# Two-layer decoder on eight cores: first weights on one queue, convolution pieces and gating redistributed, GpSimd's rests moved round the router

**Trace summary.** One profiled execution on the slowest core, in us unless ns is written; L12 is line 12 of the kernel. 1 busy time (PEld: TensorE's weight loads), 2 busy tenths in 40 slices (PEclk: granted clock), 3 DMA queues, 4 the chain that ended last, 5 costly groups with the idle time before them and its releaser, 6 DMA issues.

```text
span 157.7 us, 2687 instructions; the slowest of 8 cores (152.9 to 157.7 us)
## 1 busy us (share of the span) xinstructions
PE 142.0 (90%) x1067; PEld 124.9 (79%) x1067; DVE 72.4 (46%) x181; ACT 65.1 (41%) x130; POOL 38.5 (24%) x37
## 2 busy tenths in 40 slices
PE   7679999999887978699999999997998999999990
PEld 7579999999777965699999997854677575899980
DVE  1001233413427484845773223469955854435513
ACT  3010615150467406669622243547983000932700
POOL 0000069602902985344000000069000510000000
PEclk9999999999999999689999999999999999999998
DMA  4899999999999999999999950000000000000000
GB/s 96 184 336 344 307 305 290 331 340 324 375 336 304 315 326 326 344 364 358 320 344 326 333 213 19 4 0 0 0 4 0 4 2 0 0 4 0 0 0 33
DMA packets 6459, 29.61 MB, mean 188 GB/s; under 512 B 688, under 2 KB 1968, under 8 KB 5296
## 3 DMA queue, kind: packets, MB, share of 16 engines
q1 hardware_dynamic: 5888, 28.80, 55.6%
q10 hardware_dynamic: 560, 0.66, 1.7%
HBM read 29.32 MB, written 0.13 MB: 187 GB/s over the span
## 4 chain that ended last, share of the span: by engine, by line
PE 60%; DMA 25%; DVE 5%; ACT 4%; SPq 3%; issue 1%; DVEq 0%
DMA ring<-w_moe 20%; PE bank L863 8%; PE bank L1046 7%; DMA ring<-w_attn 5%; PE bank L1007 4%; PE bank L1011 4%; PE bank L1014 4%; PE bank L1188 4%; PE bank L1238 3%; PE bank L1235 3%; PE bank L936 3%; PE bank L1104 3%; SPq L303 2%; PE bank L1244 2%; PE bank L1029 2%; PE bank L1096 1%
## 5 line engine op out<-in xcount | busy, mean ns | idle before, releaser
L863 PE MATMUL bank<-xT,ring 128*128 128x128 f32 x192 | 26.2, 298 | 2.4 <-DMA ring<-w_attn 2.4
L863 PEld LDWEIGHTS bank<-xT,ring 128*128 128x128 f32 x192 | 25.1, 212 | 3.1 <-DMA ring<-w_attn 3.0
L446 ACT ACT_TABLE_LOAD x10 | 12.8, 1283 | 2.4 <-issue 2.2
L717 DVE SCALAR_TENSOR_TENSOR work<-bank,rw,work 128x96 f32<-128x96 f32 x32 | 7.9, 310 | 12.3 <-PE bank L1014 12.3
L1046 PE MATMUL bank<-down,work 128*128 128x256 f32 x48 | 11.5, 379 | 0.0
L627 DVE COPY work<-bank 128x512 f32<-128x512 f32 x4 | 2.8, 692 | 17.7 <-PE bank L863 17.7
L936 PE MATMUL bank<-cst 128*128 128x256 f32 x40 | 10.1, 382 | 0.0
L334 POOL TENSOR_TENSOR conv<-cT 128x256 f32<-128x256 f32 x8 | 4.6, 612 | 20.8 <-DMA cT<-ctx_t 20.8
L1046 PEld LDWEIGHTS bank<-down,work 128*128 128x128 f32 x48 | 8.6, 190 | 0.9
L356 POOL TENSOR_TENSOR moe_lo<-ring,in_conv 128x1536 fp32r<-128x1536 f32 x2 | 6.9, 3458 | 7.1 <-ACT in_conv L500 7.1
L356 POOL TENSOR_TENSOR moe_lo<-ring,rounded 128x1536 fp32r<-128x1536 f32 x2 | 6.9, 3444 | 6.9 <-ACT rounded L500 6.9
(11 more groups left out here) (170 smaller groups left out, 311.3 us busy)
## 6 DMA issues: line engine op xcount, KB each, us to landing
ring<-w_moe SPq DMA_DIRECT2D x8, 768.0 KB, 30.5
toep<-toep SPq DMA_DIRECT2D x2, 2048.0 KB, 27.2
ring<-w_attn SPq DMA_DIRECT2D x6, 512.0 KB, 11.5
down<-w_down SPq DMA_DIRECT2D x2, 1536.0 KB, 30.2
ring<-w_attn SPq DMA_DIRECT2D x2, 1024.0 KB, 17.3
wo<-w_out SPq DMA_DIRECT2D x4, 512.0 KB, 24.8
wo<-w_gu SPq DMA_DIRECT2D x1, 1536.0 KB, 31.3
wq<-w_attn SPq DMA_DIRECT2D x1, 1344.0 KB, 34.8
```

Source lines behind the costliest of these rows:

```text
L446: act.activation(spare[:, loads[0]:loads[0] + 1], eps[:], function)
L717: ins = dve.scalar_tensor_tensor(HW[:, c % 2, f], bank[:, (2, 3, 5)[c % 3], f], rw[:, EC * c + e:EC * c + e + 1], SG[:, c % 3, f], ALU.mul ...
L863: ins = pe.matmul(bank[:, w, h * S:(h + 1) * S], wqkv[:, g, w, h, k, :], xT[:, k, :], start=(k == 0), stop=(k == DK - 1))
```

**Old kernel.**

| | us |
|---|---|
| median of 3 runs (lowest, highest) | 160.16 (160.06, 160.76) |
| profiled execution, its own time | 159.48 |
| its span on the slowest core (all cores 152.9 to 157.7) | 157.7 |
| busy: TensorE / VectorE / ScalarE / GpSimd | 142.0 / 72.4 / 65.1 / 38.5 |
| TensorE waiting for w_attn in L863 | 2.4 |
| convolution, five halves behind the turn of x | 51.9 to 56.3 |
| TensorE's last pieces in the chain: transpose L1279, add of x L931, L1283 | 0.11, 0.43, 0.68 |

**Reference program.**

```python
x = layernorm(x + attn0(x))            # 16 heads of 128; w_qkv 256 x 6144, w_o 2048 x 256
x = layernorm(x + fftconv0(ctx, ctx, x))  # pairs ctx_i*ctx_j of 16 heads of 8, causal convolution over
                                          # the 256 features, + pair*D, gated: sum over i with x_i
x = layernorm(x + moe0(x))             # 32 experts, top 4: down(up(x) * silu(gate(x))), INTER 96
x = layernorm(x + attn1(x))            # 32 query heads, 8 key heads of 8, rotary, causal
x = layernorm(x + hyena1(fside, ctx, x))  # as fftconv0, kernel k, with a skip over bias
x = layernorm(x + ffn1(x))             # DFF 704, with low-rank experts, 8, top 2, rank 16
# x: (8, 128, 256) float32
```

**Patch.**

```diff
-REST_ON_DVE = (0, 5, 6, 7)
+REST_ON_DVE = (0, 4, 5, 6, 7)
-Q0_PIECES = ((0, 1), (1, 2), (2, 4))
+Q0_PIECES = ((0, 1), (1, 2), (2, 3), (3, 4))
 # SyncE, after the Q pieces of group 0 (V of group 0 was one load here, K two loads on ScalarE's queue)
+            for i in range(2):
+                cols = slice((HG + 2 * i) * DK * P, (HG + 2 * i + 2) * DK * P)
+                sp.dma_start(ring[:, cols], w_attn0[0, :, cols]).then_inc(k0_in[i], 16)
+            for i in range(2):
+                cols = slice((2 * HG + 2 * i) * DK * P, (2 * HG + 2 * i + 2) * DK * P)
+                sp.dma_start(ring[:, cols], w_attn0[0, :, cols]).then_inc(v0_in[i], 16)
 # SyncE, behind expert chunk n
-                if n in (2, 5):
-                    blocks = slice(n // 3 * NB0 // 2, (n // 3 + 1) * NB0 // 2)
-                    sp.dma_start(down0[:, blocks, :], w_down0[:, blocks, :]).then_inc(down0_in[n // 3], 16)
+                if n in (3, 6):
+                    half = n // 3 - 1
+                    blocks = slice(half * NB0 // 2, (half + 1) * NB0 // 2)
+                    sp.dma_start(down0[:, blocks, :], w_down0[:, blocks, :]).then_inc(down0_in[half], 16)
 # turn_banks
-            return ((0, 4), (7, 6), (7, 6), (6, 7), (7, 6))[n]
+            return ((0, 4), (7, 6), (7, 6), (6, 7), (7, 4))[n]
 # GpSimd
-            keep_rest(pool, 1)
+            keep_rest(pool, 1, parts=(0,))
             pool.wait_ge(xt_done, DK)
-            pool.wait_ge(y0_done, 1)
-            multiply_pairs(pool, by_block(yc[:, 0, :]), rows_of(xT, 0), by_block(yc[:, 0, :])).then_inc(gated0, 1)
+            for n in (0, 2):
+                pool.wait_ge(y0_done, n // 2 + 1)
+                multiply_pairs(pool, by_block(yc[:, n, :]), rows_of(xT, n), by_block(yc[:, n, :])).then_inc(gated0, 1)
+            keep_rest(pool, 1, parts=(1,))
             keep_rest(pool, 2)
+            pool.wait_ge(rw_done, 1)
             keep_rest(pool, 3)
-            pool.wait_ge(rw_done, 1)
-            keep_rest(pool, 4)
 # ScalarE: the two K loads go; and
             evac_turned(0)
+            evac_conv0(2)
             for c in range(2, 4):
 # VectorE
-            for n in range(1, NC):
+            for n in (1, 3):
                 dve.wait_ge(conv0_done, n + 1)
                 link(multiply_pairs(dve, by_block(yc[:, n, :]), rows_of(xT, n), by_block(bank[:, CONV0_BANKS[n], :])))
                 sum_gated(dve, n).then_inc(o0_done, 1)
-                if n == 1:
-                    dve.wait_ge(gated0, 1)
-                    sum_gated(dve, 0).then_inc(o0_done, 1)
+                dve.wait_ge(gated0, (n + 1) // 2)
+                sum_gated(dve, n - 1).then_inc(o0_done, 1)
 # VectorE, in the loop over expert chunks
-                if c in (2, 3, 4):
+                if c in (1, 2, 3, 4):
                     keep_rest(dve, c + 3)
 # TensorE
             attn_out(1)
-            conv0_half(0, 0)
+            conv0(0)
             key_weights(3)
             attn_out(2)
             attn_out(3)
-            conv0_half(0, 1).then_inc(conv0_done, 1)
-            conv0_half(1, 0)
+            conv0(1)
+            conv0_half(2, 0)
             turn(0)
-            conv0_half(1, 1).then_inc(conv0_done, 1)
-            conv0(2)
+            conv0_half(2, 1).then_inc(conv0_done, 1)
             conv0(3)
...
             weigh(0)
+            pe.wait_ge(shifted1, 5)
+            begin_with_x(O1_BANK, 3)
             turn_probs(6)
-            begin_with_x(O1_BANK, 3)
...
             turn(4)
+            begin_with_x(6, 5)
...
             for f in range(FB):
+                if f == 2:
+                    pe.wait_ge(ds_done, 1)
+                    pe.transpose(bank[:, 7, 0:S], ds[:, 0, :], ident).then_inc(ds_psum, 1)
 # ... the three products into bank 6, now on top of x
-            pe.wait_ge(ds_done, 1)
-            pe.transpose(bank[:, 7, 0:S], ds[:, 0, :], ident).then_inc(ds_psum, 1)
-            add_x(6, 5)
```

More of the change, by code:

```diff
@@ L218, in decoder_layers @@
         q0_in = [sem(f"q0_in{i}") for i in range(len(Q0_PIECES))]
-        q1_in, v0_in = sem("q1_in"), sem("v0_in")
-        k0_in = [sem(f"k0_in{i}") for i in range(2)]
+        q1_in = sem("q1_in")
+        k0_in, v0_in = ([sem(f"{n}{i}") for i in range(2)] for n in ("k0_in", "v0_in"))
         qk_in, v_in = ([None] + [sem(f"{n}_in{g}") for g in range(1, NG)] for n in ("qk", "v"))
@@ L277, in _ @@
                 sp.dma_start(ring[:, cols], w_attn0[0, :, cols]).then_inc(q0_in[i], 16)
-            cols = slice(2 * HG * DK * P, QKV)
-            sp.dma_start(ring[:, cols], w_attn0[0, :, cols]).then_inc(v0_in, 16)
+            for i in range(2):
[4 more added lines that the diff above has]
+                sp.dma_start(ring[:, cols], w_attn0[0, :, cols]).then_inc(v0_in[i], 16)
             def qk_then_v(g):
@@ L454, in _ @@
             act.dma_start(xT[:], x_t.rearrange("(k p) t -> p k t", p=P)).then_inc(xt_in, 16)
-            for i in range(2):
-                cols = slice((HG + 2 * i) * DK * P, (HG + 2 * i + 2) * DK * P)
-                act.dma_start(ring[:, cols], w_attn0[0, :, cols]).then_inc(k0_in[i], 16)
             act.wait_ge(eps_set, 1)
@@ L853, in project @@
                         pe.wait_ge(evac, g)
-                    elif w == 2:
-                        pe.wait_ge(v0_in, 16)
                     for h in range(HG):
@@ L859, in project @@
                                 pe.wait_ge(q0_in[i], 16)
-                        if g == 0 and w == 1 and h % 2 == 0:
-                            pe.wait_ge(k0_in[h // 2], 16)
+                        if g == 0 and w >= 1 and h % 2 == 0:
+                            pe.wait_ge((k0_in, v0_in)[w - 1][h // 2], 16)
                         for k in range(DK):
@@ L1274, in _ @@
             for f in range(FB):
-                pe.matmul(bank[:, 6, 0:D], hid_hi[:, f, :], wd1_hi[:, f, :], start=(f == 0), stop=False, skip_group_check=True)
+                if f == 2:
+                    pe.wait_ge(ds_done, 1)
+                    pe.transpose(bank[:, 7, 0:S], ds[:, 0, :], ident).then_inc(ds_psum, 1)
+                pe.matmul(bank[:, 6, 0:D], hid_hi[:, f, :], wd1_hi[:, f, :], start=False, stop=False, skip_group_check=True)
                 pe.matmul(bank[:, 6, 0:D], hid_lo[:, f, :], wd1_hi[:, f, :], start=False, stop=False, skip_group_check=True)
                 pe.matmul(bank[:, 6, 0:D], hid_hi[:, f, :], wd1_lo[:, f, :], start=False, stop=False, skip_group_check=True)
-            pe.wait_ge(ds_done, 1)
-            pe.transpose(bank[:, 7, 0:S], ds[:, 0, :], ident).then_inc(ds_psum, 1)
-            add_x(6, 5)
             pe.wait_ge(bd1_in, 16)
```

**Effect.** Faster: a run takes 3.1% less time than it did.

The kernel after takes 155.62 us (median of 4, 155.45 to 156.05) beside 160.44 us for the kernel before (median of 4): ratio 0.9688, 95% interval 0.9635 to 0.9741, so 3.1% faster. The profiled execution took 155.50 us, its slowest core (core 5) 153.7 us, against 157.7 us before (core 1).

A forecast was written before the change was run, and what follows sets the result against it. One stream of loads was taken to bound the kernel until about 50 us, with most gains between 50 and 65. Terms of 1.9, 0.7, 1.3, 0.8 and 0.4 sum to 5.1 us, less 0.3: 155.4 us, range 153.2 to 157.8.

The forecast's parts named there:

- The 2.4 us that TensorE waits for its first weights: Start of the projections: the wait mostly goes but turns into waiting for the stream of loads; counted as 0.
- Three convolution halves behind the turn and the even gating: After the first turn: three halves instead of five, gating shared by GpSimd and VectorE; last gated sum 1.9 us earlier.
- The rounding of chunk 3 out of the way of the square root: Second layernorm: fourth expert chunk lands before the down weights, its 1.48 us rounding no longer delays the square root; 0.7 us.
- The rounding of xT beside a rest: Before the router: the rounding took 1.84 us beside a GpSimd rest, which now waits for the router; 1.3 us.
- The low clock of the first expert products: First six product groups: 3.7 us at low clock, 2.1 at high, as idle before them shrinks; half counted, 0.8 us.
- The tail: End of the kernel: the add of x leaves the tail; 0.4 us gained.
- New waits: No place named: an allowance of 0.3 us for new waits, set against the summed gains of 5.1 us.

**Why the prediction held, and where its terms did not.**

The forecast was 155.4 us, the time 155.62 (160.44 before, ratio 0.9688). The gain comes out between about 50 and 67 us, from the first turn of x to the expert products of the third chunk. Its main cause, the largest single part though not quite half, is that GpSimd's rest of expert chunk 3 no longer runs beside VectorE's two steps on xT, ahead of the router and the expert products: moved alone in the old kernel (with the rest of chunk 4 given to VectorE) it gave a ratio of 0.9855, 1.45 of the 3.1%. In the new kernel it cannot be left out: with GpSimd's wait for the router taken out again all of the gain was lost (ratio 0.9997), by a hold of 3.53 us that the old kernel never had. The rest of the gain needs the order of the loads as well: with the down weights again ahead of chunk 3 the ratio was 0.9877. The convolution and gating shortened their own stretch by 1.2 to 1.5 us on cores with the high clock; undone alone they gave 0.9757, which is not clear of 0.9688.

- *The 2.4 us that TensorE waits for its first weights bring nothing.* Shown to within the noise. With the first loads back on two queues the ratio was 0.9654, no worse than 0.9688; the two intervals leave room for a gain of some 0.7 us (an estimate from their widths), not of 2.4. That the wait would mostly go was wrong: it is 2.7 us on the slowest core and 1.4 in the mean of the cores, against 2.4 and 2.6 before. TensorE did get ahead, and lost it again as was said: in the mean its first output products start 2.6 us earlier (28.1 against 30.7 us), the second ones 1.15 us earlier, and the first turn of x 0.2 us earlier (50.24 against 50.43), as it waits for the second output weights and then for the first layernorm, which stands behind the stream of expert chunks. The forecast had it waiting there from 48.6 us on; on the slowest core of the old kernel it ran pieces of the convolution until 50.4 and waited 1.0 us. The Trainium skill, "DMA: Bandwidth & Descriptors", section "Issuing engines are not separate DMA queues", says that loads from several engines end up on the same 16 DMA engines and that a second issuer saves little more than issue time. The times with one and with two issuing queues agree with that.
- *Three convolution halves behind the turn and the even gating: 1.9 us.* Right in kind, too large. Turn to last gated sum fell by 1.34 us in the mean (7.25 to 5.91), and by 0.3 us between the slowest cores (7.29 and 7.01). Where the clock stays high it is 5.1 to 5.4 us against 6.6 at least; but on three cores, which had waited 1.3 to 1.7 us for the turn, the three halves behind it took 4.8 to 4.9 us instead of 3.0 to 3.3, at a granted clock of 0.65. The term left the clock out of this stretch. The shorter convolution is not what makes TensorE idle there: it waited 0.7 us before the turn in the mean of the cores, against 1.1 in the old kernel, where one core had the low clock after 3.3 us. With two filling products there no core had a low clock, but cores without one are found without the filling too, and the time did not move (0.9659).
- *The rounding of chunk 3 out of the way of the square root: 0.7 us.* On the slowest cores 0.63 us (2.12 to 1.49), in the mean 0.16. As a gain over the old kernel that is right for the slowest core; as the price of the load order in the new one it was far too small. With the down weights first again, the ratio was 0.9877, some 3 us of the 4.8 gone: the last gated sum, and with it the statistics, come 1.2 to 1.5 us earlier behind the turn on cores with the high clock, so the late chunk holds the square root for longer (3.49 us against 1.49), and five of eight cores then had the low clock in the first products.
- *The rounding of xT beside a rest: 1.3 us.* Second square root to first expert product fell from 3.86 to 2.33 us between the slowest cores, 1.5 us, and 0.89 in the mean; the cast took 0.29 to 0.31 us on seven cores and 0.35 on the eighth. In the old kernel it took 0.30 to 1.84 us, and on all eight cores it ended 0.15 us after the rest beside it. The forecast looked only at the cast. With the wait for the router taken out of the new kernel the rest starts about 0.1 us after the cast (0.15 at most), and it is the subtraction behind the cast that waits, 3.53 us instead of 0.42. The Trainium skill, "SBUF — State Buffer", section "Who interferes with whom", states the rule behind this: VectorE in a two-port mode, or with two inputs from SBUF against a GpSimd instruction that reads SBUF, and GpSimd exclude each other from a shared port pair, and whichever was issued second is blocked. The trace agrees: 3.53 us beside a GpSimd instruction of 3.49 us.
- *The low clock of the first expert products: half of 1.6 us.* In the new kernel no core has it: 4.64 us in the mean instead of 5.58, and 1.4 us between the slowest cores. Half was too little for the slowest core, and about right for the mean.
- *The tail: 0.4 us.* The traces agree, and no run undid it alone: in the mean 0.72 us less from the last router's product to the end and 0.38 more between chunk 2 and that product, 0.23 of it where x is now added.
- *New waits: 0.3 us.* They are there. On core 5 the first square root stood 1.2 us behind the rounding of the second chunk, and six cores waited 0.8 to 2.7 us for the second output weights at 36 to 40 us; on core 1 the products behind that wait ran at a granted clock of 0.66. They take back the head start of the first point, and the first turn still comes no later than before.

The stretches add to 3.9 us in the mean of the cores and to 4.0 us between the slowest ones of the two profiled runs, which is what these two executions differ by (159.48 and 155.50 us); the medians differ by 4.8, as the profiled run of before was 1.0 us below its median, and the stretches do not account for the rest. The forecast's 4.8 is therefore partly luck. In the mean every gain but that of the clock was put too high (1.9, 0.7, 1.3 and 0.4 us against 1.34, 0.16, 0.89 and 0.34; the clock 0.8 against 0.94); between the slowest cores the gating was far too large (0.3 us measured) where the cast and the clock were too small (1.5 and 1.4).

**What to carry to other kernels.**

Price a move by the stretch, and once more with the other moves made: the gating, the load order and the place of the rest all stand ahead of the first expert products, so taking out the load order lost 1.9% and taking out the wait for the router 3.1% of the time, which adds to more than the whole gain. Where a long GpSimd instruction can fall beside a short step of VectorE that everything waits for, tie it to an event behind that step, and look at each step of the chain, not only the first; two chains that count from the same event meet in the same way on every core. A load whose rounding stands in a queue ahead of a layernorm's square root should land before the statistics do. And an engine that gets ahead of a stream of loads gains nothing if it meets the same stream again further on.

**What the runs showed of the hardware.**

A subtraction of 128 x 256 that takes 0.42 us took 3.53 us when a GpSimd instruction had started 0.24 us before it. TensorE's clock then stayed low for about 3 to 6 us of products, so that a hold of 3.1 us made the stretch 5.25 us longer (9.89 against 4.64 in the mean). Idle of 1.3 to 1.7 us before the turn was followed by a low clock on three cores of the kernel after, while cores kept the high one after 1.40 us with the filling products, and after 1.56 and 1.78 us in the kernel before: the idle right before does not decide it alone, and what does is left open.
